# Tile 0's second feed-forward on chosen token-expert pairs, in blocks of 128 with fetched weights

**Profile.** One profiled execution on the slowest core, in us unless ns is written; L12 is line 12 of the kernel. 1 busy time (PEld: TensorE's weight loads), 2 busy tenths in 40 slices (PEclk: granted clock), 3 DMA queues, 4 the chain that ended last, 5 costly groups with the idle time before them and its releaser, 6 DMA issues.

```text
span 295.5 us, 6265 instructions; the slowest of 8 cores (292.9 to 295.5 us)
## 1 busy us (share of the span) xinstructions
PE 262.9 (89%) x1960; PEld 204.5 (69%) x1960; DVE 208.8 (71%) x577; ACT 172.1 (58%) x422; POOL 77.3 (26%) x70
## 2 busy tenths in 40 slices
PE   0798795998999949887999699999999999999995
PEld 0642373545688736656888487777889899999994
DVE  0445775788787888899979877888645867555554
ACT  0665958979866663777766945568524334334330
POOL 1116036485576553523355330000000100000000
PEclk9999999999999985999999999999999999999999
DMA  6999300000000000000000000000000000000001
GB/s 143 296 330 306 133 0 2 0 1 3 1 0 2 1 3 0 1 2 0 2 2 2 2 0 3 0 0 3 2 0 2 1 10 28 0 2 3 1 0 38
DMA packets 2080, 9.81 MB, mean 33 GB/s; under 512 B 240, under 2 KB 384, under 8 KB 1536
## 3 DMA queue, kind: packets, MB, share of 16 engines
q1 hardware_dynamic: 2048, 9.41, 10.3%
HBM read 8.88 MB, written 0.52 MB: 32 GB/s over the span
## 4 chain that ended last, share of the span: by engine, by line
PE 72%; DVE 11%; ACT 7%; issue 6%; DMA 2%; POOL 1%; DVEq 0%; SPq 0%; ACTq 0%; POOLq 0%
PE ps L651 20%; PE ps L440 9%; PE ps L442 8%; PE ps L441 8%; PE ps L566 7%; PE ps L475 4%; DVE x L967 3%; PE ps L518 3%; PE ps L614 2%; DMA ctx_t<-ctxT 2%; PE ps L603 2%; PE ps L594 2%; PE ps L500 2%; DVE mx L774 2%; ACT kp L684 1%
## 5 line engine op out<-in xcount | busy, mean ns | idle before, releaser
L760 ACT ACTIVATE work<-ps 128x512 f32<-128x512 f32 x64 | 38.5, 603 | 62.1 <-PE ps L442 59.9
L651 PEld LDWEIGHTS ps<-w_sb,work 128*128 128x128 f32 x512 | 65.6, 191 | 7.6 <-issue 3.2
L651 PE MATMUL ps<-w_sb,work 128*128 128x128 f32 x512 | 67.4, 276 | 0.3 <-DVE x_in L986 0.3
L975 DVE SCALAR_TENSOR_TENSOR work<-work,ps 128x512 f32<-128x512 f32 x64 | 42.6, 681 | 21.5 <-ACT work L760 21.3
L1039 POOL TENSOR_TENSOR work<-work 128x512 f32<-128x512 f32 x32 | 40.9, 1277 | 43.5 <-ACT work L748 43.5
L967 DVE SCALAR_TENSOR_TENSOR x<-ps,r,x 128x128 f32<-128x128 f32 x128 | 36.0, 344 | 5.8 <-PE ps L566 4.6
L566 PEld LDWEIGHTS ps<-w,work 128*128 128x128 f32 x256 | 32.3, 192 | 9.2 <-issue 7.8
L566 PE MATMUL ps<-w,work 128*128 128x128 f32 x256 | 35.2, 280 | 2.2 <-POOL work L1039 2.2
L745 ACT ACTIVATE work<-work 128x512 f32<-128x512 f32 x32 | 20.3, 634 | 25.6 <-DVE work L954 25.6
L1013 POOL TENSOR_TENSOR rs<-vv,minus_half 128x4 f32<-128x4 f32 (+1 forms) x8 | 9.8, 1222 | 93.8 <-DVE vv L830 92.2
L954 DVE TENSOR_SCALAR work<-ps,packed 128x512 f32<-128x512 f32 x32 | 23.8, 745 | 4.7 <-PE ps L442 4.7
(11 more groups left out here) (135 smaller groups left out, 453.4 us busy)
## 6 DMA issues: line engine op xcount, KB each, us to landing
work<-w SPq DMA_DIRECT2D x1, 2048.0 KB, 17.7
w_sb<-w SPq DMA_DIRECT2D x1, 2048.0 KB, 26.2
work<-w10T SPq DMA_DIRECT2D x1, 1024.0 KB, 11.5
w<-w20T SPq DMA_DIRECT2D x1, 1024.0 KB, 20.2
ex<-qk SPq DMA_DIRECT2D x1, 512.0 KB, 5.6
ctx_t<-ctxT SPq DMA_DIRECT2D x2, 256.0 KB, 8.9
x_in<-x SPq DMA_DIRECT2D x2, 256.0 KB, 10.0
pt<-vo SPq DMA_DIRECT2D x1, 512.0 KB, 7.7
```

The costliest lines, as they stand in the source:

```text
L651: mm = pe.matmul(BANK[yb][:, P * s:P * s + P], s1[:, j % 4, P * s:P * s + P], w21_sb[:, j, :], start=(c == 0 and s == 0), stop=(c == C1 - ...
L760: act.activation(th1[:, j % 2, :], BANK[b], ACT.Tanh, scale=0.5).then_inc(th1_ready[t], 1)
L975: dve.scalar_tensor_tensor(out=s1[:, j % 4, :], in0=th1[:, j % 2, :], scalar=1.0, in1=BANK[hb], op0=ALU.add, op1=ALU.mult).then_inc(free[h ...
```

**Timings so far.**

| | us |
|---|---|
| time, median of 3 runs | 297.2 (296.92 to 297.69) |
| the profiled execution | 297.01 |
| its span, slowest core (cores 292.9 to 295.5) | 295.5 |
| TensorE (PE) busy | 262.9 (89%) |
| VectorE (DVE) busy | 208.8 (71%) |
| ScalarE (ACT) busy | 172.1 (58%) |
| GpSimd (POOL) busy | 77.3 (26%) |
| bytes moved by DMA | 9.81 MB, mean 33 GB/s |

**Computes.**

```python
x = x + cross_attention(layernorm(x), ctx, heads=8, head_dim=64)      # L0_xattn
t = rmsnorm(layernorm(x)) * scale                                     # L0_ffn: 16 experts, 4 of them per token
x = x + layernorm(x) + sum_over_e(route[e] * expert0_e(t))            # (its residual is the normalised x)
x = x + cross_attention(layernorm(x), ctx, heads=16, head_dim=8)      # L1_xattn
z = layernorm(x)
# L1_ffn: 8 experts (E1), 2 of them per token (K1), inner width 512 (F1)
logits = einsum('bsd,ed->bse', z, choice)
k_w, k_idx = top_k(softmax(logits), 2)
cw = sum(one_hot(k_idx, 8) * k_w[..., None], axis=-2)                 # zero for 6 of 8 experts
y = 0
for e in range(8):
    y = y + cw[:, e:e + 1] * (silu(z @ W1[e]) @ W2[e])
x = x + y
```

**Modification.** Tile 0's second feed-forward is computed for the 1024 chosen pairs of token and expert alone. The pairs are sorted by expert into 15 blocks of 128 slots, one expert to a block; the slots of an expert are rounded up to whole blocks. The steps are:

- rank and place: five matmuls count the pairs of each expert and each pair's place in it; about a dozen small VectorE operations make slot numbers and each block's expert.
- scatter: 8 indirect transfers (GpSimd) write rows of z to their slots in DRAM, which a transfer has filled with zeros. SyncE loads the slots back, four blocks at a time.
- turn, h1, s1, y1: per block a transpose, four float32 products with the first weights, tanh and product as before over 512 columns, and four float32 products with the second weights. The two weights of a block's expert (512 KB) come by an indirect transfer per block from a joined copy of w11 and w21 in DRAM, made at the start; a ring of four buffers takes them.
- put, get, acc1: blocks go out to DRAM, 8 indirect transfers fetch each token's two rows, VectorE weighs and adds them.

Tile 1 still computes every expert. Further, one buffer per tile holds x where there were three, so GpSimd's adding of the output biases moves behind the layer norm that reads x; other buffers share memory; GpSimd fills more constants at the start; and the order table is new.

```diff
+BLOCKS = (TILE * K1 - P) // P + E1
+SLOTS = BLOCKS * P
+PER_EXPERT = TILE // P
+GROUP = 4
+GROUPS = -(-BLOCKS // GROUP)
+RING = 4
...
+def second_routes(t):
+
+    steps = [("oT", 0), ("wo", 0), ("res1", 0), ("ln_stats", 4), ("ln_apply", 4), ("T", 4), ("gate", 1),
+             ("route_a", 1), ("route_b", 1)]
+    steps += [] if t else [("rank", 0), ("place", 0)] + [("scatter", s) for s in range(SUBS)]
+    return steps + [("route_c", 1)] + ([] if t else [("share", 0)])
+
+
+def chosen_pairs():
+
+    steps = [("fetch", b) for b in range(RING)] + [("turn", 0)]
+    for b in range(BLOCKS + 2):
+        if b < BLOCKS:
+            steps += [("h1", b)]
+        if 0 <= b - 1 < BLOCKS:
+            steps += [("s1", b - 1)]
+        if 0 <= b - 2:
+            steps += [("y1", b - 2)]
+            if b - 2 + RING < BLOCKS:
+                steps += [("fetch", b - 2 + RING)]
+            if (b - 2) % GROUP == GROUP - 1 or b - 2 == BLOCKS - 1:
+                steps += [("put", (b - 2) // GROUP)]
+        if b % GROUP == 1 and b // GROUP + 1 < GROUPS:
+            steps += [("turn", b // GROUP + 1)]
+    return steps + [("get", s) for s in range(SUBS)] + [("acc1", s) for s in range(SUBS)] + [("store", 0)]
...
-           + [of(t, second_experts()) for t in range(TILES)])
...
-         "333000333300300033033333330003033303303303333303333033033330333333003013333103301441404444444440"
-         "144014440414444144444144444414444414144144444144414144141441441114114444144444414444414441444444"
-         "444114444414444414441444455544515551115555555555555555555555555554555555555555555555555555555555"
...
+           + [of(0, chosen_pairs()), of(1, second_experts())])
...
+         "030300330003000333300030333303333033033030103303333310333033333303303303333030133330303301041141"
+         "144441444144441441411411444414444444444111444014101444144444441144441414414444441144141444144515"
+         "545554545555515555155554555455555555555555555555555555455545555455555455555455555555555555555555"
...
+            sp.dma_start(w12[:, 0:F1], w11.rearrange("p e f -> (p e) f")).then_inc(joined, 16)
+            sp.dma_start(w12[:, F1:2 * F1].rearrange("(p e) n -> p e n", e=E1),
+                         w21.rearrange("p (e c) d -> p e (c d)", c=C1)).then_inc(joined, 16)
...
+                if name == "scatter" and j == SUBS - 1:
+
+                    sp.wait_ge(scattered, 16 * SUBS * K1)
+                    for g in range(2):
+                        load_blocks(g)
...
+                elif name == "turn":
+                    pe.wait_ge(block_loaded[j], 16)
+                    wait_free(pe, b, name, j, t)
+                    for i in range(min(GROUP, BLOCKS - GROUP * j)):
+                        mm = pe.transpose(BANK[b][:, P * i:P * i + P], xb[GROUP * j + i], ident[:, :])
+                    mm.then_inc(full[b], 1)
+                elif name == "h1" and not t:
+                    if j % GROUP == 0:
+                        wait_emptied(pe, banks_of("turn", j // GROUP)[0], "turn", j // GROUP, t)
+                    pe.wait_ge(fetched[j % RING], 16 * (j // RING + 1))
+                    wait_free(pe, b, name, j, t)
+                    at = P * (j % (2 * GROUP))
+                    for c in range(C1):
+                        mm = pe.matmul(BANK[b][:, P * c:P * c + P], w12_at[j % RING][:, P * c:P * c + P],
+                                       xT[:, at:at + P], start=True, stop=True, skip_group_check=True)
+                    mm.then_inc(full[b], 1)
...
+                elif name == "y1" and not t:
+
+                    hb, last = banks_of("h1", j)[0], last_of_group(j)
+                    yb = banks_of(name, last)[0]
+                    wait_emptied(pe, hb, "h1", j, t)
+                    if j % GROUP == 0:
+                        wait_free(pe, yb, name, last, t)
+                    at = P * (j % GROUP)
+                    for c in range(C1):
+                        mm = pe.matmul(BANK[yb][:, at:at + P], s1[t][:, j % 4, P * c:P * c + P],
+                                       w12_at[j % RING][:, F1 + D * c:F1 + D * c + D],
+                                       start=(c == 0), stop=(c == C1 - 1), skip_group_check=True)
+                    mm.then_inc(full[yb] if j == last else y1_done, 1)
...
-                    if j in (1, 3):
-
-                        src, dst, bo = (x_in[t], x1[t], bo0_b) if j == 1 else (x1[t], x3[t], bo1_b)
...
+                elif name == "ln_apply" and j in (1, 3):
+
+                    if t == 0 and j == 1:
+                        pool.wait_ge(loaded["rows"], 16)
+                    pool.wait_ge(z_ready[t], j)
+                    pool.tensor_tensor(x_at[t][:, :, :], x_at[t][:, :, :],
+                                       (bo0_b if j == 1 else bo1_b).unsqueeze(1).to_broadcast([P, SUBS, D]),
+                                       ALU.add).then_inc(bias_added[t], 1)
...
+                elif name == "scatter":
+                    if j == 0:
+                        pool.wait_ge(zeroed, 16)
+                        pool.wait_ge(z_ready[t], 4)
+                        pool.wait_ge(slot_ready, 1)
+                    for k in range(K1):
+                        at = slot[:, K1 * j + k:K1 * j + k + 1]
+                        pool.indirect_dma_start(out=slots_in, out_offset=bass.IndirectOffsetOnAxis(ap=at, axis=0),
+                                                in_=z[t][:, j, :], in_offset=None).then_inc(scattered, 16)
+                elif name == "fetch":
+
+                    if j == 0:
+                        pool.wait_ge(owner_ready, 1)
+                        pool.wait_ge(joined, 32)
+                    if j >= RING:
+                        wait_y1_done(pool, j - RING)
+                    pool.indirect_dma_start(out=w12_at[j % RING], out_offset=None, in_=w12,
+                                            in_offset=bass.IndirectOffsetOnAxis(ap=rows_at[:, j:j + 1], axis=0)
+                                            ).then_inc(fetched[j % RING], 16)
+                elif name == "get":
+                    if j == 0:
+                        for g in range(GROUPS):
+                            pool.wait_ge(put_done[g], 16)
+                    for k in range(K1):
+                        at = slot[:, K1 * j + k:K1 * j + k + 1]
+                        to = D * (K1 * j + k)
+                        pool.indirect_dma_start(out=picked[:, to:to + D], out_offset=None, in_=slots_out,
+                                                in_offset=bass.IndirectOffsetOnAxis(ap=at, axis=0)
+                                                ).then_inc(get_done[j], 16)
```

More of the change, by code:

```diff
@@ L192, with last_of_group @@
 TURNS = [s for s in first_experts() if s[0] in ("h0", "y0")]
+BLOCK_TURNS = [s for s in chosen_pairs() if s[0] in ("turn", "h1")]
+def last_of_group(b):
+    return min(b - b % GROUP + GROUP, BLOCKS) - 1
 def banks_of(name, j, t=0):
@@ L222, in banks_of @@
         return [4] if j == SUBS - 1 else []
+    if name in ("turn", "h1") and not t:
+        return [5 + BLOCK_TURNS.index((name, j)) % 2]
     if name == "h1":
-        return [(5, 6, 3)[j % 3]] if t else [5 + j % 2]
+        return [(0, 1, 3)[j % 3]]
+    if name == "y1" and not t:
+        return [7] if j == last_of_group(j) else []
     if name == "y1":
-        return [(7, 2)[j // C1 % 2] if t else 7] if j % C1 == C1 - 1 else []
+        return [(2, 4)[j // C1 % 2]] if j % C1 == C1 - 1 else []
     return []
@@ L280, in build_program @@
         minus_half = sb("minus_half", [P, 2, SUBS])
+        ones = sb("ones", [P, P])
+        earlier = sb("earlier", [P, P])
+        zeros = sb("zeros", [P, D])
+        above = sb("above", [P, PER_EXPERT])
+        before = sb("before", [P, E1, E1 * PER_EXPERT])
+        block_at = sb("block_at", [P, BLOCKS])
+        row_at = sb("row_at", [P, 1])
         band = sb("band", [P, HB])
         bands = sb("bands", [P, H1])
[L285 to L289, removed]
+        ctx_z = per_tile("ctx_z", [P, 2, TILE])
+        ctx_t = [v[:, 0, :] for v in ctx_z]
+        zT = [v[:, 1, :] for v in ctx_z]
+        x_at = per_tile("x_at", [P, SUBS, D])
         z = per_tile("z", [P, SUBS, D])
-        zT = per_tile("zT", [P, TILE])
         st = per_tile("st", [P, SUBS, 6])
@@ L360, in build_program @@
         w11_split = sem("w11_split")
+        zeroed = sem("zeroed")
+        joined = sem("joined")
+        sel_ready = sem("sel_ready")
+        place_step = sem("place_step")
+        slot_ready = sem("slot_ready")
+        owner_ready = sem("owner_ready")
+        scattered = sem("scattered")
+        block_loaded = [sem(f"block_loaded_{g}") for g in range(GROUPS)]
+        fetched = [sem(f"fetched_{i}") for i in range(RING)]
+        y1_done = sem("y1_done")
+        share_step = sem("share_step")
+        put_done = [sem(f"put_done_{g}") for g in range(GROUPS)]
+        get_done = [sem(f"get_done_{s}") for s in range(SUBS)]
+        acc_step = sem("acc_step")
         banding = sem("banding")
@@ L480, in _ @@
```

(49 more changed lines are left out.)

246 lines of the change are left out of this document (190 added, 56 removed).

**Effect.** The kernel now needs 5.4% more time.

The changed kernel takes 314.05 us (median of 4 runs, 311.45 to 316.84); the kernel before took 297.06 us beside it. The ratio is 1.054 (95% interval 1.048 to 1.060): slower by 5.4%.

The account below looks back on a forecast made before the run. TensorE, busy all 20 us from 250 to 270 us, was taken as the bound. The sum was 297.2 - 18.6 + 6 for the start + 1 for late fetches = 285.6, say 286 us, range 276 to 299.

Parts of the forecast that it names:

- TensorE saves 18.6 us on the path that sets the end.: Tile 0's second feed-forward: 49.6 us of TensorE work removed, 31 us added, so 18.6 us saved on the end-setting path.
- The 6 us for which TensorE was to stand at the first block: Start of tile 0's blocks: ranking, placing, scatters, load and transpose come first, so TensorE stands about 6 us.
- The 1.28 us of GpSimd for each indirect transfer: Issue of indirect transfers on GpSimd: each estimated like a GpSimd product, 1.28 us, so eight scatters need about 10 us.
- The rival that forecast 308 us: Transfers take 3 us of GpSimd each, first experts stall 14 us more, blocks wait about 1 us each; slower: chance 0.24.
- some 10 us less work were expected: VectorE: about 20 us saved in products and additions, perhaps 10 paid back in placing and copies; not the limit there.
- Fifteen fetches that "should mostly keep ahead", for 1 us: Weight fetches, one per block: GpSimd otherwise free, so they mostly keep ahead; 1 us added for fetches late now and then.

**Why the prediction was wrong.**

The change was forecast to make the kernel faster (286 us, 276 to 299); it made it 5.4% slower, 314 us.

**The main cause.** Tile 1's chain, not TensorE's sum of work, sets the end: first experts, layer norm, second attention, layer norm, then 32 pieces that can't start earlier. Two transposes of tile 1 mark it, the third ahead of its second attention and the fourth ahead of its second feed-forward. Between them the kernel before needed 57.1 us and the changed one 64.1 on its slowest core, because the eleven later of the fifteen weight fetches are issued too late; and behind the fourth transpose that core needed 63.9 us where 56.6 were needed, because ScalarE stands and TensorE hardly moves while the result rows are fetched. That is 7.0 and 7.3 us of the 14.3 us between the two spans. With the eleven later weight fetches and the result fetches left out, the slowest of cores 4 to 7 of another chip took 297.0 us against 295.0 before: little of the loss is left. (The changed kernel itself wasn't run on that chip.)

**"TensorE saves 18.6 us on the path that sets the end."** This step failed. The saving in work is real (TensorE's busy time fell by 10.4 us although part of it ran at half clock), but it isn't the path's. Before, TensorE was full between the two transposes because tile 0's pieces filled what tile 1's attention left open. With the blocks in and no wait for weights that stretch took 55.1 us, 2 us less than before: TensorE was busy for 46.7 of them and stood for 8.4, and its granted clock was 0.89, which can have cost at most some 6 us (an estimate, 0.11 of 55.1). With all of tile 0's blocks taken out, the stretch still took 44 us with TensorE busy for 26 of them at a clock of 0.58, and the kernel was only 8.9 us faster than before on cores 4 to 7. So about 2 of the 18.6 us showed there. The sum of busy time of the fullest engine was taken for the length of the path.

**The 6 us for which TensorE was to stand at the first block.** The size was not far off, the place and the reason were wrong. TensorE stood 9.5 us, not for the scatters but for tile 1's layer norm. Without the scatters the pause was 7.8 us on most cores and the kernel no faster (1.053 times the kernel before, interval 1.049 to 1.057). Before, this pause had been covered: TensorE worked 9.8 of the 11.3 us ahead of that transpose, mostly on tile 0's pieces, which were ready at 170 us, while the first block now starts at 187.6 us. Filling the pause isn't simply a gain: with the first blocks moved into it (and scatter and expert choice left out) tile 1's transpose came about 9 us later, and the kernel took 312.4 us.

**The 1.28 us of GpSimd for each indirect transfer.** Right: 0.95 us each and 1.22 us from one to the next. GpSimd held tile 1's layer norm up by 1.9 us. The rival that forecast 308 us was the nearest in time; its first half, 3 us per issue, was wrong, its second, about a microsecond of waiting per block, was near (10.3 us over fifteen blocks). VectorE came out as forecast too: some 10 us less work were expected, and it is 11.2 us less.

**Fifteen fetches that "should mostly keep ahead", for 1 us.** This term was mis-sized: 10.3 us of waiting on the slowest core. Four buffers look like a lead of four blocks. But a block's second product follows its first by two blocks, the fetch waits for that second product, and so one block's work (1.8 us) and a few steps of attention cover a fetch that takes 5.5 to 6.7 us from the product that frees the buffer to the product that needs it. With eight buffers and the same transfers the stretch between the two transposes fell from 64.0 to 56.5 us (medians of the cores). The Trainium skill, "DMA: Bandwidth & Descriptors", section "Anatomy of one DMA — SWDGE (gpsimd) path", fits a transfer by 2.0 us plus its bytes over 436 GB/s, an estimate of 3.2 us for these 512 KB. The trace has 4.6 to 5.8 us with eight cores fetching at once, and that is what counts here.

**The stop during the result fetches** wasn't in the prediction at all. While eight transfers of 128 rows of 512 bytes run, ScalarE stands 6.0 to 8.4 us on the four cores of one die, and at the end of that time TensorE gets one matmul per 0.73 us. With these transfers left out the stop was gone on all cores, and the last stretch on the cores that had it went from 58.4 to 63.5 us to 56.0 to 56.4. As the slowest core counts, four cores are enough.

**What stays open.** TensorE's granted clock was 0.5 (1.2 of 2.4 GHz) from 178 to 188 us, behind the pause, where before it was 1.0. The Trainium skill, "TensorE: Matmul & The Clock Gate", section "What's actually happening", says that the clock is gated to half unless the engine has lately been busy; the trace agrees. Its price isn't measured: 36 unread products in the pause held the clock at 1.0 only while they ran, and the time behind them got no shorter (58.1 us against 56.5 without them on another chip). How the result fetches stop ScalarE, and why only on one die, is not shown. Nor is the whole of a smaller loss: in the median of the cores the third transpose came 2.8 us later than before, and leaving out the scatters brought it about 2 us forward.

**What to carry to other kernels.**

Work that fills the gaps of another chain isn't on the path, however full the engine is: before removing it, ask how long the chain takes with that work left out (here 44 of 57 us, part of it at half clock). The lead of a ring is not its number of buffers but the work between the step that frees a buffer and the next that needs it; count that in microseconds against the transfer. And when work is moved into transfers, look at what the transfers stop on the other engines, core by core.

**What the runs showed of the hardware that was not expected.**

- Eight indirect transfers of 128 rows of 512 bytes each, issued 1.22 us apart, went with a stop of ScalarE of 6.0 to 8.4 us on four cores of one die and none on the other four (cores 0 to 3 in the changed kernel's trace, cores 4 to 7 on another chip). The trace puts the idle time down to "another core or an unknown queue", the core's DMA engines were busy for 0.19 of the time, and leaving the transfers out removed the stop.
- Eight weight fetches of 512 KB in a row filled the DMA engines (share 0.98, 287 GB/s from 190 to 200 us on core 7 of the run with eight weight buffers, the unread products and no result fetches), and on that core ScalarE stood 26.7 us ahead of one copy, twice the 13.0 us of the changed kernel.
- With tile 0's blocks left out, TensorE's granted clock was 0.58 on average over the 44 us between tile 1's third and fourth transpose, in which it was busy 26 us by the records, in single steps between waits; in the same stretch with the blocks in and no later weight fetches, busy 47 of 55 us, it was 0.89.
